# An eight-core macaron block: three key tiles scaled on ScalarE, one transposed sum moved ahead, score products and exponentials in another order

## The chip, the cores and the metric

The kernel runs on the eight cores of one Trainium2 chip. Each core computes 256 of the 2,048 rows of the output. The metric is the device time in microseconds of the slowest core. A program here is five streams of instructions, one for each engine (TensorE, VectorE, ScalarE, GpSimd, SyncE), written out in order by hand; they meet only through semaphores, so an instruction that waits holds up everything behind it on its engine.

## What is computed

```python
def _L0_attn_ref(x, W):
    scores = jnp.einsum('btd,bsd->bts', x, x) * scale
    probs = jax.nn.softmax(scores, axis=-1)
    vacuum_mask = probs < THRESH                      # 0.01
    vac_sum = jnp.where(vacuum_mask, probs, 0.0).sum(axis=-1, keepdims=True)
    casimir = jnp.einsum('btd,od->bto', jnp.broadcast_to(vac_sum, (B, T, D)), W)
    sparse_probs = jnp.where(vacuum_mask, 0.0, probs)
    sparse_probs = sparse_probs / (sparse_probs.sum(axis=-1, keepdims=True) + 1e-09)
    return jnp.einsum('bts,bsd->btd', sparse_probs, x) + casimir * 0.01
...
x = L0_attn_x                                         # (2, 1024, 128)
x = x + 0.5 * _L0_ffn_ref(_layernorm(x), ...)         # 4 experts, top 2 by a router
x = x + _L0_attn_ref(_layernorm(x), L0_attn_W)
x = x + 0.5 * _L0_ffn_ref(_layernorm(x), ...)
```

## The kernel before

Four cores share one batch of 1,024 tokens. A core holds all 1,024 tokens as eight tiles of 128 (`X`), its own two first. It runs the first expert layer over all eight tiles, since attention needs every token as a key, and the attention and the second expert layer for its own two tiles alone. Products split into rounded high and low parts run through both layers; the rest is full fp32, where one product is two instructions on TensorE.

The first expert layer goes by two chunks of four tiles. Most shares of a chunk are made transposed, gated and added up in `y_sum` on VectorE. `back` (L524) transposes such a sum with four TensorE instructions, and `residual` (L1080) adds it to `X`. The last two shares of the second chunk are made by rows: `rows_down` (L443) multiplies them on TensorE, and `residual_by_rows` (L1087) adds them tile by tile on VectorE. In the kernel before, `back(BACK_BASE, 1)`, the second chunk's, stands between the two `rows_down` of one unit.

Then comes attention. Its keys are in three parts: part 0 is tiles 0 to 3 (512 keys), part 1 is tiles 4 and 5, part END is tiles 6 and 7 (256 keys each). Each tile is normalised into `aN`: (X - mean) * rstd on VectorE (`normalise`, L927), except tiles 4 and 5, which ScalarE makes (`normalise_part1`, L759) as X * rstd + shift, with the shift -mean * rstd from `shift_of_norm` (L938) on VectorE. The powers for rstd are GpSimd's (`rstd`, L875). `normed_T` (L548) transposes a part into PSUM, and ScalarE copies it to `aT` (`aT_copy`, L767).

A score product is named by its part and the query tile: (c, q). TensorE makes them in `SCORE_ORDER`, ScalarE exponentiates in `EXP_ORDER` and leaves row sums; the exponential is one instruction and a second one reads its sum. VectorE adds them: `early_sum` the first two, `threshold` the third times 0.01. `keep` (L1149) then cuts a piece of a row of exponentials at the threshold and sums what is kept. Query tile 0 has pieces of 256, 256 and 512 keys, query tile 1 two of 512. Each piece is transposed (`kept_T`, L571), copied by ScalarE (`keptT_copy`, L776) and multiplied with `aN` (`attend`, L579). `full_sum`, `kept_sums`, `attention_vacuum` and `attention_out` (L1157 to L1189) finish one query tile's attention on VectorE in small steps; `att_small` counts these. `keep_warm` issues products of zeros. After attention each own tile is normalised, transposed (`x_T`) and goes through the second expert layer, first `own_ups`, to the end.

The order around the change is thus the written order of three streams: TensorE's from `back` to `own_ups(0)`, ScalarE's from `load_exp_table` to `load_gelu_table`, VectorE's from the four `normalise` steps to `attention_out(1)`.

Of the kernel before, what the change touches and what calls it, by code (L numbers as in the profile page):

```python
# [11 lines left out]
P = 128  # L12
# [8 lines left out]
OT = 2  # L21
# [13 lines left out]
def build(nc, data, out):  # L35
# [60 lines left out]
    WARM_FOR_MASK, WARM_FOR_COPY = 5, 2  # L96
# [29 lines left out]
    with ExitStack() as ctx:  # L126
# [30 lines left out]
        neg_mean_rstd = sb("neg_mean_rstd", [P, OT])  # L157
        c_exp, c_sum, y_shift = sb("c_exp", [P, E]), sb("c_sum", [P, 1]), sb("y_shift", [P, E])
        w_sum_all = sb("w_sum_all", [P, D])
# [9 lines left out]
        class Norm:  # L169
# [33 lines left out]
        Z_early, Z, Z_thresh, kept_sum, inv_Z, vac, vac_share, den, inv_den = (  # L203
            sb(n, [P, OT]) for n in ("Z_early", "Z", "Z_thresh", "kept_sum", "inv_Z", "vac", "vac_share", "den", "inv_den"))
# [14 lines left out]
        part1_done = sem("part1_done")  # L219
# [100 lines left out]
        SCORE_ORDER = [(0, q) for q in range(OT)] + [(c, q) for q in range(OT) for c in range(1, NPART)]  # L320
        EXP_ORDER = [(0, 0), (0, 1), (1, 0), (END, 0), (1, 1), (END, 1)]
# [64 lines left out]
        def _(pe):  # L386
# [161 lines left out]
            def normed_T(c):  # L548
# [91 lines left out]
            for c, q in SCORE_ORDER[:OT]:  # L640
                scores(c, q)
# [3 lines left out]
            for c, q in SCORE_ORDER[OT:]:  # L645
# [12 lines left out]
            attend(1, 1, N // 2, N - P)  # L658
            x_T(OWN_PART)
            attend(1, 1, N - P, N)  # L660
# [25 lines left out]
        def _(act):  # L686
# [72 lines left out]
            def normalise_part1():  # L759

                act.wait_ge(nmr_done, 1)
                first, n = PARTS[1]
                for t in range(first, first + n):
                    nc.scalar.activation(aN[:, t, :], X[:, t, :], ACT.Identity, bias=neg_mean_rstd[:, t - first:t - first + 1],
                                         scale=att_norm.rstd[:, t:t + 1]).then_inc(part1_done, 1)

            def aT_copy(c):  # L767
# [608 lines left out]
```

## Time and profile before

| | us |
|---|---|
| time, median of 3 runs (lowest, highest) | 91.46 (91.03, 91.62) |
| the profiled execution's own time | 92.05 |
| its slowest core's span (others 88.5 to 89.3) | 90.3 |
| TensorE busy | 84.5 (94%) |
| VectorE busy | 65.9 (73%) |
| ScalarE busy | 58.8 (65%) |
| GpSimd busy | 20.6 (23%) |

The profile is of one execution, on the core that took longest in it. Its span runs from the first to the last instruction, and the 1.8 us up to the execution's time lie around it. Times in the rows further down are counted from the span's start. In a row of the timeline, "x4" stands for four instructions of a kind merged into one row, with the time from the first's start to the last's end; what stands in brackets is how long the engine was idle before it and what ended that. PE is TensorE, DVE VectorE, ACT ScalarE, POOL GpSimd.

### The profile page before, as it was taken

What the parts mean: (1) busy time and instruction counts of PE and PEld (TensorE: products, weight loads), DVE (VectorE), ACT (ScalarE), POOL (GpSimd) and SP (SyncE); (2) the same over time, 40 slices, a digit from 0 to 9 for tenths busy, and PEclk for the clock granted to TensorE, in tenths of its full rate; (3) what the DMA queues carried; (4) which work ended last, traced back from release to release, by engine and by line L of the source; (5) the groups of instructions that cost most, each with busy time, mean ns of one, the idle gap of its engine ahead of it and who ended that gap; (6) DMA issues with size and microseconds to landing.
All of it is one profiled execution on the core that took longest, in us unless ns stands there. A gap on an engine that the chain in (4) does not pass through costs nothing.

```text
span 90.3 us, 1511 instructions; the slowest of 8 cores (88.5 to 90.3 us)
## 1 busy us (share of the span) xinstructions
PE 84.5 (94%) x498; PEld 71.8 (80%) x498; DVE 65.9 (73%) x225; ACT 58.8 (65%) x127; POOL 20.6 (23%) x33
## 2 busy tenths in 40 slices
PE   3999769999999999999999999999999999999990
PEld 3769568866878887877888899995679979999980
DVE  2375057979999898799998978998289871894241
ACT  0733299886979769696868664846875557839210
POOL 5060054280000068583241002207000201000000
PEclk9999999999999999999999999999999999999999
DMA  0979670004720004720000000000000000000001
GB/s 10 269 182 239 193 267 37 0 1 61 305 116 4 0 0 65 305 102 0 0 0 7 0 0 0 0 0 0 0 0 11 0 0 0 0 7 0 0 0 58
DMA packets 2719, 5.05 MB, mean 56 GB/s; under 512 B 536, under 2 KB 1432, under 8 KB 2456
## 3 DMA queue, kind: packets, MB, share of 16 engines
q1 hardware_dynamic: 2136, 4.56, 17.6%
q10 hardware_dynamic: 576, 0.41, 1.5%
q8 instruction: 4, 0.07, 0.3%
q14 instruction: 3, 0.02, 0.1%
HBM read 4.80 MB, written 0.16 MB: 55 GB/s over the span
## 4 chain that ended last, share of the span: by engine, by line
PE 74%; DMA 11%; DVE 7%; ACT 3%; SPq 1%; issue 1%
DMA w_raw<-data 11%; PE h_ps L413 9%; PE h_ps L407 8%; PE h_ps L410 8%; PE y_ps L448 8%; PE y_ps L487 7%; PE y_ps L489 6%; PE y_ps L488 6%; PE y_ps L484 4%; PE h_ps L427 3%; PE y_ps L586 2%; PE h_ps L576 2%; PE prep_ps L586 2%; DVE X L1108 2%; ACT expS L773 1%; DVE aN L930 1%
## 5 line engine op out<-in xcount | busy, mean ns | idle before, releaser
L1046 DVE TENSOR_TENSOR h_lo<-h_ps,h_hi 128x512 fp32r<-128x512 f32 x24 | 16.4, 684 | 2.2 <-ACT h_ps L711 1.9
L707 ACT ACTIVATE h_hi<-h_ps,w_in_sb 128x512 fp32r<-128x512 f32 x19 | 13.1, 691 | 6.0 <-PE h_ps L413 5.6
L711 ACT ACTIVATE h_ps<-h_ps,w_in_sb 128x512 f32<-128x512 f32 x24 | 15.8, 659 | 0.8 <-PE h_ps L413 0.8
L407 PE MATMUL h_ps<-xT_hi,w_hi 128*128 128x512 f32 (+1 forms) x40 | 14.8, 371 | 0.0
L413 PE MATMUL h_ps<-xT_lo,w_hi 128*128 128x512 f32 (+1 forms) x40 | 14.3, 356 | 0.0
L711 ACT ACTIVATE h_full<-h_ps,w_in_sb 128x256 f32<-128x256 f32 x26 | 10.5, 474 | 5.4 <-PE h_ps L413 5.4
L410 PE MATMUL h_ps<-xT_hi,w_lo 128*128 128x512 f32 (+1 forms) x40 | 13.9, 348 | 0.0
L448 PE MATMUL y_ps<-w_raw,h_full 128*128 128x128 f32 x88 | 11.0, 276 | 0.0
L448 PEld LDWEIGHTS y_ps<-w_raw,h_full 128*128 128x128 f32 x88 | 10.4, 192 | 0.1
L487 PE MATMUL y_ps<-h_hi,w_lo 128*128 128x512 f32 x24 | 9.9, 412 | 0.2 <-issue 0.2
L489 PE MATMUL y_ps<-h_hi,w_hi 128*128 128x512 f32 x24 | 9.5, 395 | 0.0
L488 PE MATMUL y_ps<-h_lo,w_hi 128*128 128x512 f32 x24 | 9.5, 395 | 0.0
L413 PEld LDWEIGHTS h_ps<-xT_lo,w_hi 128*128 128x128 f32 x40 | 7.5, 188 | 1.8 <-DVE xT_lo L951 0.7
L407 PEld LDWEIGHTS h_ps<-xT_hi,w_hi 128*128 128x128 f32 x40 | 7.5, 188 | 1.6 <-ACT xT_hi L688 0.4
L410 PEld LDWEIGHTS h_ps<-xT_hi,w_lo 128*128 128x128 f32 x40 | 7.5, 188 | 1.2
L860 POOL TENSOR_TENSOR w_lo<-w_in_sb,w_hi 128x512 fp32r<-128x512 f32 x3 | 3.9, 1285 | 18.5 <-DVE y_sum L1060 12.5
L878 POOL TENSOR_TENSOR ffn_rstd<-ffn_mean_var,neg_half 128x2 f32<-128x2 f32 (+2 forms) x5 | 3.7, 734 | 15.0 <-DVE ffn_mean_var L924 15.0
L598 PE MATMUL h_ps<-warm 128*128 128x512 f32 x13 | 5.3, 577 | 1.5 <-DVE warm L1197 1.5
L1108 DVE SCALAR_TENSOR_TENSOR X<-y_ps,row_gates,X 128x128 f32<-128x128 f32 x11 | 3.4, 344 | 4.0 <-PE y_ps L448 3.8
L865 POOL TENSOR_TENSOR w_lo<-w_raw,w_hi 128x512 fp32r<-128x512 f32 x4 | 5.1, 1290 | 2.9 <-DVE ffn_normed L930 2.5
L878 POOL TENSOR_TENSOR att_rstd<-att_mean_var,neg_half 128x1 f32<-128x1 f32 (+2 forms) x4 | 2.8, 705 | 12.3 <-DVE att_mean_var L924 12.3
L487 PEld LDWEIGHTS y_ps<-h_hi,w_lo 128*128 128x128 f32 x24 | 4.5, 188 | 1.3 <-issue 0.6
(159 smaller groups left out, 166.9 us busy)
## 6 DMA issues: line engine op xcount, KB each, us to landing
gate_all<-gate_dram SPq DMA_DIRECT2D x2, 1024.0 KB, 5.2
w_raw<-data SPq DMA_DIRECT2D x4, 256.0 KB, 10.3
w_in_sb<-data SPq DMA_DIRECT2D x3, 256.0 KB, 10.5
X<-data SPq DMA_DIRECT2D x2, 128.0 KB, 3.1
X<-data SPq DMA_DIRECT2D x1, 256.0 KB, 10.0
w_in_sb<-data ACTq DMA_DIRECT2D x1, 136.0 KB, 3.6
w_in_sb<-data ACTq DMA_DIRECT2D x1, 128.0 KB, 3.1
const_in<-data ACTq DMA_DIRECT2D x1, 70.0 KB, 9.7
```

The lines of the kernel that those rows point to most:

```text
L407: mm(ps, hi, hi_x, start=True, stop=False)
L410: mm(ps, lo, hi_x, start=False, stop=False)
L413: last = mm(ps, hi, lo_x, start=False, stop=True)
L448: last = mm(rows_ps(share, t), h_full[:, u % NBUF, i * n + t * P:i * n + (t + 1) * P], w2_raw[:, k, :], start=(k % HT == 0 and (t == 0 or ...
L487: mm(ps, w2_lo[:, k, :], hi, start=start, stop=False)
L488: mm(ps, w2_hi[:, k, :], lo, start=False, stop=False)
L489: last = mm(ps, w2_hi[:, k, :], hi, start=False, stop=stop)
L598: mm(h_ps[:, NBUF - 1, :], warm[:, 0:P], warm[:], start=True, stop=True)
L707: nc.scalar.activation(h_hi[:, b, cols], h_ps[:, b, cols], ACT.Gelu, bias=b1_col[:, k:k + 1])
L711: last = nc.scalar.activation(full[:, b, cols], h_ps[:, b, cols], ACT.Gelu, bias=b1_col[:, k:k + 1])
L878: gp.tensor_tensor(norm.rstd[:, t], norm.mean_var[:, t, 1], neg_half[:, t], ALU.pow).then_inc(norm.rstd_done, 1)
L1046: ve.tensor_tensor(h_lo[:, b, :], h_ps[:, b, :], h_hi[:, b, :], ALU.subtract).then_inc(h_lo_done, 1)
```

## The change

- ScalarE scales tiles 1 to 3 of part 0 ahead of its load of the exponentials' table (`scale_tiles(0, 1, 4)`); VectorE makes their shift and normalises tile 0 alone. `shift_of_norm` takes a part.
- TensorE issues `back(BACK_BASE, 1)` ahead of both `rows_down` of the unit.
- The score product (0, 1) moves from second place to behind the three of query tile 0; exponentials take the same order.
- `aT_copy` of parts 1 and END moves from ScalarE to VectorE, behind the last `normalise`.
- ScalarE copies the first transposed piece, `keptT_copy(0, 0)`, ahead of the last exponential (END, 1).
- On VectorE the third cut of tile 0 goes ahead of `early_sum(1)`, `full_sum(0)` goes behind the first cut of tile 1, and `full_sum(1)` behind `attention_out(0)` and its norm's start.
- The vacuum share is one instruction, kept_sum * inv_Z - 1, and the negative sign goes into the weight's row sum; a step of `kept_sums` and a wait less for each tile.
- Five warm products become two; in the second query tile's last piece four instructions instead of two stand behind the own tile's transpose.

```diff
-    WARM_FOR_MASK, WARM_FOR_COPY = 5, 2
+    WARM_FOR_MASK, WARM_FOR_COPY = 2, 2
...
-        SCORE_ORDER = [(0, q) for q in range(OT)] + [(c, q) for q in range(OT) for c in range(1, NPART)]
-        EXP_ORDER = [(0, 0), (0, 1), (1, 0), (END, 0), (1, 1), (END, 1)]
+        SCORE_ORDER = [(c, q) for q in range(OT) for c in range(NPART)]
+        EXP_ORDER = SCORE_ORDER
...
                 for t in range(n):
-                    if c == 1:
-                        pe.wait_ge(part1_done, t + 1)
+
+                    if c == 1 or c == 0 and t > 0:
+                        pe.wait_ge(scaled_by_act, first + t)
                     else:
-                        pe.wait_ge(att_norm.y_done, first + t + 1 - (OT if c == END else 0))
+                        pe.wait_ge(att_norm.y_done, t + 1 + (c == END))
...
                 pe.wait_ge(kept_done, piece_count(q, i))
+                if (q, i) == (0, OT):
+
+                    pe.wait_ge(exp_done, exp_count(0, 1))
...
+            back(BACK_BASE, 1)
             pe.wait_ge(h_gelu, BACK_UNIT + 1)
-            rows_down(BACK_UNIT, range(OT - 1))
-            back(BACK_BASE, 1)
-            rows_down(BACK_UNIT, range(OT - 1, OT))
+            rows_down(BACK_UNIT, range(OT))
...
-            for c, q in SCORE_ORDER[:OT]:
-                scores(c, q)
+            scores(0, 0)
             normed_T(1)
             W_row_sums()
             normed_T(END)
-            for c, q in SCORE_ORDER[OT:]:
+            for c, q in SCORE_ORDER[1:]:
                 scores(c, q)
...
-            attend(1, 1, N // 2, N - P)
+            attend(1, 1, N // 2, N - OT * P)
             x_T(OWN_PART)
-            attend(1, 1, N - P, N)
+            attend(1, 1, N - OT * P, N)
...
+            def scale_tiles(part, first, end):
+
+                act.wait_ge(nmr_done, part + 1)
+                for t in range(first, end):
+                    nc.scalar.activation(aN[:, t, :], X[:, t, :], ACT.Identity, bias=neg_mean_rstd[:, t:t + 1],
+                                         scale=att_norm.rstd[:, t:t + 1]).then_inc(scaled_by_act, 1)
...
+            scale_tiles(0, 1, PARTS[0][1])
             load_exp_table()
-            aT_copy(0)
-            normalise_part1()
-            exp(0, 0)
-            aT_copy(1)
-            exp(0, 1)
-            aT_copy(END)
-            exp(1, 0)
-            exp(END, 0)
-            exp(1, 1)
+            first_aT_copy()
+            scale_tiles(1, PARTS[1][0], PARTS[END][0])
+            for c, q in EXP_ORDER[:-1]:
+                exp(c, q)
+            keptT_copy(0, 0)
             exp(END, 1)
-            for q in range(OT):
-                for i in range(len(PIECES[q])):
-                    keptT_copy(q, i)
+            keptT_copy(0, 1)
+            keptT_copy(0, 2)
+            for i in range(len(PIECES[1])):
+                keptT_copy(1, i)
...
-            def shift_of_norm():
-
-                dve.wait_ge(att_norm.rstd_done, 2)
-                first, n = PARTS[1]
+            def shift_of_norm(part):
+
+                dve.wait_ge(att_norm.rstd_done, part + 1)
+                first, n = PARTS[part]
...
+            def aT_copy(c):
+
+
+                dve.wait_ge(aT_ps, c + 1)
+                ve.tensor_copy(aT[:, keys(c)], aT_ps_of(c)).then_inc(aT_done, 1)
...
-                ve.tensor_tensor(vac[:, one], Z[:, one], kept_sum[:, one], ALU.subtract).then_inc(att_small[q], 1)
+                ve.tensor_scalar(neg_vac_share[:, one], kept_sum[:, one], inv_Z[:, one], 1.0, ALU.mult,
+                                 ALU.subtract).then_inc(att_small[q], 1)
...
-                dve.wait_ge(att_small[q], 4)
-                ve.tensor_tensor(vac_share[:, one], vac[:, one], inv_Z[:, one], ALU.mult).then_inc(att_small[q], 1)
...
-            normalise(att_norm, aN, 1, *PARTS[0])
+            shift_of_norm(0)
+            normalise(att_norm, aN, 1, 0, 1)
...
                 normalise(att_norm, aN, c + 1, *ATT_NORMS[c])
+            aT_copy(1)
+            aT_copy(END)
             W_row_sum_copy()
             early_sum(0)
 
             threshold(0)
             keep(0, 0)
             keep(0, 1)
+            keep(0, 2)
             early_sum(1)
-            keep(0, 2)
             threshold(1)
+            keep(1, 0)
             full_sum(0)
-            keep(1, 0)
             kept_sums(0)
             attention_vacuum(0)
             keep(1, 1)
-            full_sum(1)
             attention_out(0)
             own_norm_start(0)
+            full_sum(1)
             kept_sums(1)
```

## Rows read from the trace of the kernel before

**Rows 1.** The chain that ended last, 61 to 67 us: start, us, what.

```profile
61.75 0.88 ACT aN L764 x2
...
64.51 0.70 PE y_ps L569 x2
65.21 0.43 PE h_ps L569 x2
...
66.07 0.59 PE y_ps L593 x5
```

**Rows 2.** Stretches: A:B, length, busy PE, PEld, DVE, ACT, POOL, granted clock, DMA share, GB/s.

```profile
61.20:63.40 2.20, 2.20 (x10) 1.19 (x9) 1.61 (x8) 1.63 (x5) 1.36 (x3) 1.00 0.00 0
```

**Rows 3.** Timeline, 56 to 62 us: start, us, engine, line, operation, out<-in, count, idle before.

```profile
56.59 1.50 PE L448 MATMUL y_ps<-w_raw,h_full 128*128 128x128 f32 x12
56.78 0.84 ACT L711 ACTIVATE h_full<-h_ps,w_in_sb 128x256 f32<-128x256 f32 x2 [0.56 <-PE h_ps L413]
56.86 0.69 DVE L1068 TENSOR_TENSOR y_sum<-y_sum,y_gated 128x512 f32<-128x512 f32 x1
57.47 1.11 DVE L930 TENSOR_SCALAR aN<-X,att_mean_var,att_rstd 128x128 f32<-128x128 f32 x4
57.64 1.28 ACT L692 ACT_TABLE_LOAD   x1
...
59.70 0.60 PE L559 MATMUL prep_ps<-ident,aN 128*128 128x128 f32 x4
...
60.13 1.06 PE L448 MATMUL h_ps<-w_raw,h_full 128*128 128x128 f32 x8
...
60.33 0.60 ACT L688 ACTIVATE aT<-prep_ps 128x512 f32<-128x512 f32 x1 [1.20 <-PE prep_ps L559]
...
61.23 0.35 DVE L1108 SCALAR_TENSOR_TENSOR X<-h_ps,row_gates,X 128x128 f32<-128x128 f32 x1
```

**Rows 4.** Timeline, 61.5 to 66.5 us.

```profile
61.52 1.45 PE L569 MATMUL h_ps<-aT 128*128 128x512 f32 x3
...
62.87 0.35 DVE L930 TENSOR_SCALAR aN<-X,att_mean_var,att_rstd 128x128 f32<-128x128 f32 x1 [0.17 <-POOL att_rstd L878]
...
64.07 0.39 ACT L688 ACTIVATE aT<-y_ps 128x256 f32<-128x256 f32 x1
64.40 0.38 ACT L773 ACTIVATE expS<-h_ps 128x256 f32<-128x256 f32 x1
...
65.25 0.38 ACT L773 ACTIVATE expS<-y_ps 128x256 f32<-128x256 f32 x1 [0.38 <-PE y_ps L569]
...
65.83 0.21 DVE L1146 TENSOR_SCALAR Z_thresh<-Z_part,Z_early 128x1 f32<-128x1 f32 x1 [0.77 <-ACT expS L773]
...
66.08 0.48 DVE L1153 SCALAR_TENSOR_TENSOR kept<-expS,Z_thresh 128x256 f32<-128x256 f32 x1
...
66.49 0.48 DVE L1153 SCALAR_TENSOR_TENSOR kept<-expS,Z_thresh 128x256 f32<-128x256 f32 x1
```

**Rows 5.** Timeline, 66.5 to 74 us.

```profile
66.63 0.84 PE L576 MATMUL h_ps<-ident,kept 128*128 128x128 f32 x4
...
67.64 0.21 DVE L1146 TENSOR_SCALAR Z_thresh<-Z_part,Z_early 128x1 f32<-128x1 f32 x1
...
68.03 0.73 DVE L1153 SCALAR_TENSOR_TENSOR kept<-expS,Z_thresh 128x512 f32<-128x512 f32 x1
...
69.60 0.75 DVE L1153 SCALAR_TENSOR_TENSOR kept<-expS,Z_thresh 128x512 f32<-128x512 f32 x1
...
70.67 0.35 DVE L1188 SCALAR_TENSOR_TENSOR X<-y_ps,inv_den,X 128x128 f32<-128x128 f32 x1
...
73.01 0.29 DVE L936 COPY own_xT<-y_ps 128x128 f32<-128x128 f32 x1 [0.16 <-PE y_ps L500]
73.34 0.35 DVE L1188 SCALAR_TENSOR_TENSOR X<-prep_ps,inv_den,X 128x128 f32<-128x128 f32 x1
```

**Rows 6.** Groups by shape, one line of VectorE: count | busy us, mean ns | idle before.

```profile
L951 DVE TENSOR_TENSOR xT_lo<-prep_ps,xT_hi 128x256 fp32r<-128x256 f32 x1 | 0.4, 425 | 0.4 <-ACT xT_hi L688 0.4
```

More of the change, by code:

```diff
@@ L156, in build @@
         before = sb("before", [P, E, E])
-        neg_mean_rstd = sb("neg_mean_rstd", [P, OT])
+        neg_mean_rstd = sb("neg_mean_rstd", [P, NT])
         c_exp, c_sum, y_shift = sb("c_exp", [P, E]), sb("c_sum", [P, 1]), sb("y_shift", [P, E])
-        w_sum_all = sb("w_sum_all", [P, D])
+        neg_w_sum = sb("neg_w_sum", [P, D])
         warm = sb("warm", [P, GW], F32R)
@@ L202, in build @@
         Z_part, kept_part = sb("Z_part", [P, OT, NPART]), sb("kept_part", [P, OT, NPART])
-        Z_early, Z, Z_thresh, kept_sum, inv_Z, vac, vac_share, den, inv_den = (
-            sb(n, [P, OT]) for n in ("Z_early", "Z", "Z_thresh", "kept_sum", "inv_Z", "vac", "vac_share", "den", "inv_den"))
+        Z_early, Z, Z_thresh, kept_sum, inv_Z, neg_vac_share, den, inv_den = (
+            sb(n, [P, OT]) for n in ("Z_early", "Z", "Z_thresh", "kept_sum", "inv_Z", "neg_vac_share", "den", "inv_den"))
         h_ps = ctx.enter_context(nc.psum_tensor("h_ps", [P, NBUF, GW], F32))
@@ L218, in build @@
         eps_group, nmr_done = sem("eps_group"), sem("nmr_done")
-        part1_done = sem("part1_done")
+        scaled_by_act = sem("scaled_by_act")
         wr_zero, wr_hi_done, wr_done = sem("wr_zero"), sem("wr_hi_done"), sem("wr_done")
@@ L757, in w2_split_hi, with first_aT_copy @@
                 copy(w2_hi[:, w2_tiles(e), :], w2_raw[:, w2_tiles(e), :]).then_inc(w2_hi_done, 1)
-            def normalise_part1():
-                act.wait_ge(nmr_done, 1)
-                first, n = PARTS[1]
[L763 to L767, printed above, removed]
-                act.wait_ge(aT_ps, c + 1)
-                copy(aT[:, keys(c)], aT_ps_of(c)).then_inc(aT_done, 1)
+            def scale_tiles(part, first, end):
[3 more added lines that the diff above has]
+                                         scale=att_norm.rstd[:, t:t + 1]).then_inc(scaled_by_act, 1)
+            def first_aT_copy():
+                act.wait_ge(aT_ps, 1)
+                copy(aT[:, keys(0)], aT_ps_of(0)).then_inc(aT_done, 1)
             def exp(c, q):
@@ L936, in first_own_copy @@
                 ve.tensor_copy(part_of(OWN_PART, own_xT), xT_ps_of(OWN_PART)).then_inc(own_xT_done, 1)
-            def shift_of_norm():
-                dve.wait_ge(att_norm.rstd_done, 2)
-                first, n = PARTS[1]
-                ve.scalar_tensor_tensor(out=neg_mean_rstd[:], in0=att_norm.mean_var[:, first:first + n, 0], scalar=-1.0,
+            def shift_of_norm(part):
+                dve.wait_ge(att_norm.rstd_done, part + 1)
+                first, n = PARTS[part]
+                ve.scalar_tensor_tensor(out=neg_mean_rstd[:, first:first + n], in0=att_norm.mean_var[:, first:first + n, 0], scalar=-1.0,
                                         in1=att_norm.rstd[:, first:first + n], op0=ALU.mult, op1=ALU.mult).then_inc(nmr_done, 1)
@@ L1179, in attention_vacuum @@
                 dve.wait_ge(w_sum_done, 1)
-                dve.wait_ge(att_small[q], 6)
-                ve.scalar_tensor_tensor(out=X[:, q, :], in0=w_sum_all[:], scalar=vac_share[:, q:q + 1], in1=X[:, q, :],
+                dve.wait_ge(att_small[q], 4)
+                ve.scalar_tensor_tensor(out=X[:, q, :], in0=neg_w_sum[:], scalar=neg_vac_share[:, q:q + 1], in1=X[:, q, :],
                                         op0=ALU.mult, op1=ALU.add).then_inc(att_vac, 1)
@@ L1185, in attention_out @@
                 dve.wait_ge(att_vac, q + 1)
-                dve.wait_ge(att_small[q], 7)
+                dve.wait_ge(att_small[q], 6)
                 dve.wait_ge(att_ps_done, q + 1)
@@ L1288, in _ @@
             norm_var(att_norm, end_tile, 1, end_tile)
-            shift_of_norm()
+            shift_of_norm(1)
             dve.wait_ge(gated, OWN_SHARE)
```

2 lines of the change are left out of this document (1 added, 1 removed).

## The prediction

> **What bounds the kernel now.** I read the page first, then the chain that ended last, then the timeline of 56 to 74 us engine by engine, the stretches with their granted clock, and the groups by shape for single prices. Up to 56 us and again from 73.4 us the chain is TensorE's products; every line that the change touches lies between. There it passes from engine to engine [rows 1]: ScalarE scales two key tiles (61.75), TensorE makes score products (64.51 and 65.21) and spins warm ones until VectorE's cut is there (66.07). So what counts is when each hand-over happens, not how busy an engine is. TensorE's granted clock is 1.00 there, its 2.4 GHz level [rows 2].
>
> Three facts of the timeline decide. TensorE has no slack around the second chunk's sum: the row add that starts at 61.23 waits for the last of its products, which end at 61.19 [rows 3]. ScalarE idles 1.20 us before the first key copy [rows 3]. And VectorE waits 0.77 us for the first threshold (65.83) and from then on has no such wait: second threshold at 67.64, cuts of the second query tile at 68.03 and 69.60, first attention add at 70.67 [rows 4, 5].
>
> **Front, 57 to 62 us.** Three of VectorE's four normalise steps leave. Four take 1.11 us, the last of them 0.35 [rows 3, 4], so they stand (1.11 - 0.35) / 3 = 0.25 apart and three are worth 0.76. The shift of four values comes in, about 0.03 of VectorE's time before its successor starts.
>
> The sum's four transposes move ahead of four product instructions. The sum is finished at 56.86 + 0.69 = 57.55. TensorE, with twelve instructions in 1.50 us and so 0.112 apart, is past the eight before the transposes at about 57.47. It sees VectorE's end 0.06 later (a cut from 66.08 for 0.48, its transposes at 66.63 [rows 4, 5]), that is at 57.61. So it idles, and with the restart of its pipeline everything behind is 0.20 later than now. The transposes themselves are through near 58.27 and the residual starts at 58.31, about 0.3 sooner. But the eight row products that VectorE wants next now stand behind the transposes and end at 59.16: a wait. And the last row products end at 61.19 + 0.20 = 61.39, so the add that waits for them starts at 61.43 instead of 61.23: the second wait. Behind it in VectorE's order stand the statistics of tiles 6 and 7 and the shift for tiles 4 and 5. VectorE's 0.76 us ends in these two waits, and from here all is **0.20 later**.
>
> ScalarE's three scalings: two took 0.88 [rows 1], so 0.40 apart and 0.48 for the last: from 57.63, when the shift is there, to 58.90. Load and warm-up were over at 60.33 - 1.20 = 59.13, which is 1.49 after the load's start; now at 58.92 + 1.49 = 60.41. The transposes that the first key copy needs end at 59.70 + 0.60 = 60.30 now, 60.50 then: the copy starts at 60.53 either way. ScalarE's extra work costs nothing, with 0.12 of the old idle time left as cover; were that gone, each 0.1 would delay the first score product by 0.1.
>
> Here a rule stands against the rows: the Trainium skill, ScalarE: Activation LUTs, section What ACT_TABLE_LOAD costs, counts a drain of about 1.38 us on top of 1.28 for each switch; by it the load would outrun its cover. In this trace the load starts 0.02 after the gelu before it (56.78 + 0.84) and takes 1.28 [rows 3]: the trace disagrees. By the trace the step adds nothing; by the rule it would add some 0.45 more to the end, an estimate (the second rival).
>
> **Scores, 61 to 67 us.** The first product runs from 61.2 to 62.3, ScalarE scales tiles 4 and 5 from 61.95 to 62.83. Their transposes no longer queue behind a second long product; they wait for the scaling and end at 63.21. VectorE normalises tile 7 at 63.06 (62.87 now) and then copies both pairs out of PSUM. Such a copy of 128x256 on VectorE isn't in the trace. It lies between the 128x128 copy (0.29, at 73.01) and the 128x256 cut (0.48); I take the 0.425 of the subtraction that reads 128x256 from PSUM [rows 4 to 6], nearest in size and source. So 63.32 to 63.75, and after tile 7's transposes 63.83 to 64.26. The vacuum's weight copy and the early sum behind them are done by 65.2, before they are needed. Score products of the first query tile: from 63.80, and from 64.31 for 0.70 [rows 1] to 65.01. That is 0.20 earlier than now, and so are the exponential (65.05 for 65.25) and, 0.58 behind its start, the **first threshold: 65.63 for 65.83** [rows 4]. Cuts follow at 65.88, 66.29 and 66.70 (0.25 behind it, then 0.41 apart).
>
> Behind the first tile's products now stands the 512-key product of the second, two instructions 0.43 apart (three in 1.45 from 61.52, of which 0.59 for the last alone), and two 256-key products of 0.43 each when nothing is waited for [rows 1, 4]. TensorE is through at 64.85 + 0.86 + 0.43 + 0.43 = 66.57. Three warm products fewer, 0.12 each (0.59 for five [rows 1]), save 0.35; with the two left it comes to the first cut's transposes at **66.81, now 66.63** [rows 5]. The cut was ready for them at 66.42: TensorE has become the last to arrive. They end at 67.19.
>
> Now ScalarE's order bites: the copy of this piece stands ahead of the last exponential. The copy starts at 67.23, the exponential 0.32 after it (64.07 to 64.40 [rows 4]) at 67.55, and with the same 0.58 the **second threshold comes at 68.13, now 67.64**. VectorE is through with the third cut (0.73) and the early sum at 67.52 and idles 0.6 us where it never paused. The wait of the third piece's transposes for an exponential (of 65.91 to 66.6) is over long before they are issued and costs nothing.
>
> **Cuts and tail, 68 to 74 us.** From threshold to cut it is 0.25 (65.83 to 66.08) where the full sum in between made it 0.39: first cut of the second tile at 68.38, now 68.03. From there to the second cut it was 1.57; the full sum, now behind, adds 0.26 (two small dependent steps), the vacuum's two small steps made one take off 0.07: 70.14, now 69.60. The first attention add comes 0.76 behind (a cut and its sum) instead of 1.07, having lost the second full sum: 70.90, now 70.67. Its norm on VectorE and POOL follows as before, so the own tile's transpose is 0.25 later, at 72.90. The second cut's transposes (70.95), ScalarE's copy of them (71.64 to 72.24) and the products go in a row; four of the last eight instructions now stand behind the own tile's transpose instead of two, and end at 73.68. The second attention add follows at 73.74, now 73.34 [rows 5]. From there no step changes. No DMA moves, SP's queue holds none of it, and POOL's powers only follow VectorE.
>
> **Sum**, as steps of lateness against now: +0.20 (row add at 61.43), -0.40 to the first threshold (-0.20), +0.69 to the second (+0.49), -0.14 to the first cut of the second tile (+0.35), +0.19 to its second cut (+0.54), -0.14 in the tail: **+0.40** at the second attention add, and so at the end. The profiled execution took 92.05 us and becomes 92.45; 91.46 is the median of the runs, and with it the forecast is 91.86, said as 91.9.
>
> **Rivals.**
> *The exponential isn't late* (ends not slower). Place: the last exponential behind the first piece's copy. If TensorE came to those transposes 0.6 us sooner, the second threshold would follow the early sum at 67.52, the cuts come at 67.8 and 69.5, and the end 0.1 earlier than now: 91.35. It is linear; from 0.4 us sooner on the change isn't slower. For it: two copies at the lower bound of 0.29 give 0.13 each. Against it: the score products alone hold TensorE until 66.57.
> *The table load loses its cover.* If ScalarE were ready for the first key copy 1.3 us later, as if the load took twice its row, the first product would end at 63.6, the transposes of tiles 4 to 7 some 0.45 later, and all behind: 92.3. For it only that the load now follows three scalings; against it its row. By the drain rule of the Trainium skill (ScalarE: Activation LUTs, What ACT_TABLE_LOAD costs) it would be this case.
> *The clock falls.* Three warm products fewer, and idle of up to 0.4 us near 62.3 and 70.7. At 1.2 GHz the 2.5 us of TensorE's work from 64.31 to 66.81 could double: beyond 93. Against it: 1.00 even where weights were loaded for only 1.19 us of 2.20 [rows 2].
> *A real gain.* VectorE's 0.76 us is all that the change frees ahead of the scores, less than 1%; the spread of runs would have to add to it.
>
> **Numbers.** Forecast 0.73, exponential not late 0.14, table load 0.06, clock 0.04, real gain 0.03 (and 0.01 of spread to the faster side). The forecast's own range runs from +0.15 (both copies at 0.29) to +0.75 (the cover gone too): 91.6 to 92.2. The runs shown differ by 0.6 us, and the first two rivals reach to 91.35 and 92.3, and the lowest run is 0.4 under the median, so the range is 91.0 to 92.4. About 1% (0.9 us) is what a measurement of this kernel can tell from no change: faster 0.04, within 1% 0.86, slower 0.10 (the clock, half of the table load, the forecast's upper tail).
>
> **What would show it.** The last row add at 61.4; the first key copy at 60.5 right behind its transposes; the first threshold near 65.6; the first cut's transposes near 66.8 with no wait for VectorE; an idle VectorE ahead of the second threshold, released by ScalarE's exponential; the second cut near 70.1. A second threshold at 67.5 without a wait, or a first key copy that waits for ScalarE, would make the prediction wrong in that step.

## The result and the profile after

The changed kernel takes 91.91 us (median of 22 runs) and the kernel before, on the same chip, 91.34 us (22 runs). The ratio is 1.0059 with a 95% interval of 1.0037 to 1.0081: **slower by 0.6%**, about 0.5 us, and within the 1% that the prediction called no change. Ratios and their intervals are estimated from fast runs alone, those in which no die lagged at a lower clock, so a ratio need not be the quotient of the medians beside it.

| | before | after |
|---|---|---|
| time, median | 91.34 | 91.91 |
| the profiled execution's own time | 92.05 | 92.01 |
| its slowest core's span | 90.3 | 90.2 |

The profiled executions don't show the 0.5 us in their totals. The page of the kernel after begins:

```profile
span 90.2 us, 1505 instructions; the slowest of 8 cores (89.4 to 90.2 us)
```

The reason is where an execution stands when the changed stretch begins. The second chunk's last addition to `y_sum` started at 56.86 in the profile before [rows 3] and at 56.30 in the one after; over the cores of all the traces it lies between 54.9 and 56.9, and no edit touches anything ahead of it. From here on I therefore measure from the start of that addition. On this ruler the eight cores of one trace agree within 0.02 us at every moment of the tables and within 0.05 to 0.13 at the end, and the end of the kernel lies 33.40 behind the addition before the change and 33.91 after it: **0.51 us later**, which is what the timed runs say. The table gives medians over the eight cores; the forecast column is the prediction's times less 56.86, and its end is 33.40 + 0.40.

| us behind the start of the last `y_sum` addition | before | forecast | after |
|---|---|---|---|
| first key copy (ScalarE) | 3.47 | 3.67 | 3.66 |
| last row add (VectorE) | 4.37 | 4.57 | 4.56 |
| first threshold | 8.97 | 8.77 | 8.76 |
| transposes of the first cut (TensorE) | 9.77 | 9.95 | 9.93 |
| second threshold | 10.78 | 11.27 | 11.21 |
| first cut of the second tile | 11.16 | 11.52 | 11.61 |
| second cut of the second tile | 12.73 | 13.28 | 13.39 |
| first attention add | 13.81 | 14.04 | 14.11 |
| second attention add | 16.47 | 16.88 | 17.03 |
| end | 33.40 | 33.80 | 33.91 |

The timeline of the kernel after, 56 to 62 us, is the counterpart of [rows 3]:

```profile
56.30 0.69 DVE L1067 TENSOR_TENSOR y_sum<-y_sum,y_gated 128x512 f32<-128x512 f32 x1
...
57.04 0.42 PEld L532 LDWEIGHTS y_ps<-ident,y_sum 128*128 128x128 f32 x4 [0.16 <-DVE y_sum L1067]
...
57.10 1.26 ACT L765 ACTIVATE aN<-X,neg_mean_rstd,att_rstd 128x128 f32<-128x128 f32 x3
...
57.81 0.69 DVE L1083 SCALAR_TENSOR_TENSOR X<-y_ps,X 128x512 f32<-128x512 f32 x1 [0.49 <-PE y_ps L532]
58.38 1.28 ACT L694 ACT_TABLE_LOAD   x1
58.71 0.61 DVE L1107 SCALAR_TENSOR_TENSOR X<-y_ps,row_gates,X 128x128 f32<-128x128 f32 x2 [0.20 <-PE y_ps L448]
...
59.32 0.60 PE L560 MATMUL prep_ps<-ident,aN 128*128 128x128 f32 x4
...
59.67 0.20 ACT L694 ACTIVATE exp_warm<-ones 128x1 f32<-128x1 f32 x1
...
59.96 0.60 ACT L690 ACTIVATE aT<-prep_ps 128x512 f32<-128x512 f32 x1
...
60.86 0.35 DVE L1107 SCALAR_TENSOR_TENSOR X<-h_ps,row_gates,X 128x128 f32<-128x128 f32 x1 [0.23 <-PE h_ps L448]
```

TensorE now waits for the sum (0.16), and VectorE meets three waits for TensorE (0.49, 0.20, 0.23): the 0.76 us taken off it ahead of them lengthen the waits and don't bring the last row add forward. The last row add waits for products that come 0.2 later. ScalarE's load starts 0.02 behind its scalings (57.10 + 1.26) and is over with the warm-up at 59.87; the key copy starts at 59.96 behind the transposes' end at 59.92, not behind ScalarE.

The same timeline from 62 to 74 us answers [rows 4, 5]:

```profile
62.75 0.93 DVE L1140 COPY aT<-y_ps 128x256 f32<-128x256 f32 x2
...
65.05 0.21 DVE L1151 TENSOR_SCALAR Z_thresh<-Z_part,Z_early 128x1 f32<-128x1 f32 x1 [0.43 <-ACT expS L774]
...
66.23 0.60 PE L580 MATMUL h_ps<-ident,kept 128*128 128x128 f32 x4
...
66.65 0.38 ACT L690 ACTIVATE keptT<-h_ps 128x256 f32<-128x256 f32 x1 [0.27 <-PE h_ps L580]
...
66.93 0.38 ACT L774 ACTIVATE expS<-prep_ps 128x256 f32<-128x256 f32 x1
...
67.50 0.21 DVE L1151 TENSOR_SCALAR Z_thresh<-Z_part,Z_early 128x1 f32<-128x1 f32 x1 [0.56 <-ACT expS L774]
...
67.91 0.75 DVE L1158 SCALAR_TENSOR_TENSOR kept<-expS,Z_thresh 128x512 f32<-128x512 f32 x1 [0.19 <-DVE Z_thresh L1151]
...
69.69 0.75 DVE L1158 SCALAR_TENSOR_TENSOR kept<-expS,Z_thresh 128x512 f32<-128x512 f32 x1
...
70.41 0.35 DVE L1192 SCALAR_TENSOR_TENSOR X<-y_ps,inv_den,X 128x128 f32<-128x128 f32 x1
...
72.58 0.61 PE L590 MATMUL prep_ps<-aN,keptT 128*128 128x128 f32 x4
...
73.33 0.35 DVE L1192 SCALAR_TENSOR_TENSOR X<-prep_ps,inv_den,X 128x128 f32<-128x128 f32 x1 [0.25 <-PE prep_ps L590]
```

The wait ahead of the first threshold has shrunk (0.43, it was 0.77), and a new one of 0.56 stands ahead of the second, released by ScalarE's exponential, which starts behind the copy of the first piece. A second, smaller gap wasn't foreseen: 0.19 idle between that threshold and the cut behind it. The chain that ended last, cut to 66 to 68 us (start, us, what), passes through all of it; DVEq is VectorE's sequencer, here the wait's release, and "issue" is time in which an engine waits for nothing that the profile shows:

```profile
66.16 0.24 PE y_ps L597 x2
66.39 0.23 PE h_ps L580 x2
66.63 0.02 issue
66.65 0.38 ACT keptT L690
67.03 0.37 ACT expS L774 x2
67.41 0.03 issue
67.43 0.02 DVEq L1150
67.45 0.05 issue
67.50 0.22 DVE Z_thresh L1151
67.73 0.18 issue
67.91 0.75 DVE kept L1158
```

TensorE's granted clock is 1.00, its 2.4 GHz level, in the two stretches where it has less to do or fewer warm products than before (columns as in [rows 2]):

```profile
60.60:62.80 2.20, 1.92 (x9) 0.87 (x8) 1.57 (x9) 1.42 (x4) 1.31 (x3) 1.00 0.00 0
65.30:67.40 2.10, 2.08 (x14) 1.77 (x14) 1.65 (x7) 1.80 (x8) 0.00 (x0) 1.00 0.00 0
```

### The profile page after: what moved, and what is told of

Read it like the earlier page. It is cut to its first block, busy times and chain, and to the rows that moved or that the text cites. A ratio compares the mean times of both kernels' runs of the same rounds, so it can differ in the third digit from the quotient of the medians.

```text
span 90.2 us, 1505 instructions; the slowest of 8 cores (89.4 to 90.2 us)
## 1 busy us (share of the span) xinstructions
PE 85.2 (94%) x495; PEld 71.5 (79%) x495; DVE 65.6 (73%) x223; ACT 59.1 (66%) x128; POOL 20.5 (23%) x33
## 3 DMA queue, kind: packets, MB, share of 16 engines
q1 hardware_dynamic: 2136, 4.56, 17.9%
## 4 chain that ended last, share of the span: by engine, by line
PE 84%; DMA 5%; DVE 5%; ACT 1%; issue 1%; SPq 0%; DVEq 0%
PE y_ps L448 11%; PE h_ps L413 10%; PE h_ps L407 10%; PE h_ps L410 10%; PE y_ps L487 7%; PE y_ps L489 6%; PE y_ps L488 6%; DMA X<-data 5%; PE y_ps L484 4%; PE h_ps L427 3%; PE h_ps L570 2%; PE prep_ps L590 2%; DVE kept L1158 2%; PE y_ps L560 1%; PE prep_ps L500 1%
## 5 line engine op out<-in xcount | busy, mean ns | idle before, releaser
L602 PE MATMUL h_ps<-warm 128*128 128x512 f32 x13 | 5.8, 611 | 1.5 <-DVE warm L1201 1.5
L602 PEld LDWEIGHTS h_ps<-warm 128*128 128x128 f32 x13 | 3.8, 310 | 2.3 <-DVE warm L1201 1.5
```

What stands on the lines that cost most here:

```text
L602: mm(h_ps[:, NBUF - 1, :], warm[:, 0:P], warm[:], start=True, stop=True)
```

## The experiments

The theory: the change loses 0.2 us where the sum moves ahead of the row products, wins 0.4 up to the first threshold through VectorE's copies, loses more than that again because the last exponential comes late, and loses the rest in the tail. The rivals were that the late exponential doesn't matter because something else ends as late, and that the table load costs something. Ten kernels undo or isolate single parts; two more ask about the gap of 0.19. All moments are on the ruler above, medians over eight cores.

| kernel | first threshold | first cut's transposes | second threshold | second cut | first attention add | second | end | end against after |
|---|---|---|---|---|---|---|---|---|
| before | 8.97 | 9.77 | 10.78 | 12.73 | 13.81 | 16.47 | 33.40 | -0.51 |
| after | 8.76 | 9.93 | 11.21 | 13.39 | 14.11 | 17.03 | 33.91 | |
| e1 last exponential first | 8.76 | 9.93 | 10.69 | 12.74 | 13.92 | 16.84 | 33.73 | -0.18 |
| e2 sum's place as before | 8.56 | 9.74 | 11.02 | 13.20 | 13.92 | 16.84 | 33.71 | -0.20 |
| e3 full sum in the idle time | 8.76 | 9.93 | 11.21 | 12.99 | 13.96 | 16.88 | 33.77 | -0.14 |
| e4 no warm products | 8.76 | 9.70 | 10.97 | 13.16 | 13.87 | 16.79 | 33.67 | -0.24 |
| e5 before, sum moved alone | 9.16 | 9.96 | 10.97 | 12.93 | 14.00 | 16.67 | 33.58 | -0.33 |
| e6 score product second again | 8.79 | 9.59 | 10.92 | 13.10 | 13.82 | 16.75 | 33.63 | -0.28 |
| e7 e1, e2 and e3 together | 8.56 | 9.74 | 10.65 | 12.43 | 13.73 | 16.65 | 33.53 | -0.38 |
| e8 e7 and the old split | 8.56 | 9.74 | 10.65 | 12.43 | 13.73 | 16.42 | 33.36 | -0.55 |
| e9 e8, third piece early | 8.56 | 9.50 | 10.65 | 12.43 | 13.46 | 16.11 | 33.06 | -0.85 |
| e10 before, scaling alone | 8.97 | 9.77 | 10.78 | 12.74 | 13.81 | 16.48 | 33.41 | -0.50 |
| e11 after, a step far ahead | 8.76 | 9.93 | 11.57 | 13.60 | 14.32 | 17.24 | 34.09 | +0.18 |
| e12 after, a step next to it | 8.75 | 9.93 | 11.57 | 13.60 | 14.32 | 17.24 | 34.13 | +0.22 |

**e1: the last exponential ahead of the first piece's copy.**

```diff
-            keptT_copy(0, 0)
             exp(END, 1)
+            keptT_copy(0, 0)
```

> The changed kernel, but ScalarE makes the last exponential (END, 1) ahead of the first piece's copy again. Theory: VectorE's wait of 0.56 us for the second threshold comes from this order. The last score product is there 9.9 us after the start of the second chunk's last addition, so the second threshold comes at about +10.7 (changed kernel: +11.2) and the wait is under 0.1 us; the first copy comes 0.13 later, which holds TensorE's attend, so only about 0.2 us of the 0.5 reach the end: 0.2 us faster than the changed kernel, still 0.3 slower than the kernel before. Rival (the copy order is harmless, the late score product (0, 1) alone delays the threshold): the threshold stays at +11.1 to +11.2 and the end where it is.

Measured: 91.55 us beside 91.35 for the kernel before, ratio 1.0035 (1.0010 to 1.0060); the end comes 0.18 sooner than after. The timeline of this kernel has no wait ahead of the second threshold, and a new one at the first attention add:

```profile
66.63 0.21 DVE L1151 TENSOR_SCALAR Z_thresh<-Z_part,Z_early 128x1 f32<-128x1 f32 x1
...
69.87 0.35 DVE L1192 SCALAR_TENSOR_TENSOR X<-y_ps,inv_den,X 128x128 f32<-128x128 f32 x1 [0.42 <-PE y_ps L590]
```

So the late exponential is on the path: moving it frees the threshold by 0.52 and the second cut by 0.65. Only 0.18 of that reaches the end, because TensorE's products of the first tile are the next to be late.

**e2: the sum's transposes between the row products again.**

```diff
-            back(BACK_BASE, 1)
             pe.wait_ge(h_gelu, BACK_UNIT + 1)
-            rows_down(BACK_UNIT, range(OT))
+            rows_down(BACK_UNIT, range(OT - 1))
+            back(BACK_BASE, 1)
+            rows_down(BACK_UNIT, range(OT - 1, OT))
```

> The changed kernel, but the second chunk's sum is transposed between the two row products again. Theory: moving it ahead costs 0.20 us, because TensorE idles for the sum and the last row add waits for TensorE; so the last row add comes at +4.37 instead of +4.56 us after the start of the last addition, all behind it 0.19 earlier, the end 0.2 us faster than the changed kernel. Rival (VectorE's earlier residual is worth what TensorE's idling costs): no change, or slower by up to 0.1.

Measured: 91.77 us beside 91.35, ratio 1.0055 (1.0028 to 1.0081). On the ruler every moment from the last row add (4.37) to the end is 0.19 to 0.20 sooner. The timed medians don't separate it from the kernel after, since the interval is wider than the 0.2%.

**e5: the opposite, the kernel before with the sum moved ahead alone.**

```diff
-            pe.wait_ge(h_gelu, BACK_UNIT + 1)
-            rows_down(BACK_UNIT, range(OT - 1))
             back(BACK_BASE, 1)
-            rows_down(BACK_UNIT, range(OT - 1, OT))
+            pe.wait_ge(h_gelu, BACK_UNIT + 1)
+            rows_down(BACK_UNIT, range(OT))
```

> The kernel before, with one part of the change alone: the second chunk's sum is transposed ahead of both row products. Theory: 0.19 to 0.20 us slower than the kernel before, all of it at the last row add (+4.56 us after the start of the last addition, +4.37 before), and VectorE, which still normalises four tiles, starts the residual no sooner than now (+1.77). Rival: faster, since the residual's transposes are there sooner.

Measured: 91.59 us beside 91.03, ratio 1.0025 (0.9988 to 1.0063); end +0.18 against before, and its timeline has the add waiting for the row products as the kernel after has:

```profile
57.89 0.68 DVE L1083 SCALAR_TENSOR_TENSOR X<-y_ps,X 128x512 f32<-128x512 f32 x1
...
60.81 0.35 DVE L1107 SCALAR_TENSOR_TENSOR X<-h_ps,row_gates,X 128x128 f32<-128x128 f32 x1 [0.24 <-PE h_ps L448]
```

One detail missed: the residual came 0.13 sooner than before (1.64 against 1.77), where I had it unmoved. VectorE's last normalise step runs from 1.38 to 1.72 in both kernels, and here the residual starts before its end; the sum's transposes end at 1.66 before and at 1.40 here. So in the kernel before it was the transposes that the residual had waited for, and not VectorE's steps. e2 and e5 agree: the early sum costs 0.2 and buys nothing, since what waits for it isn't late.

**e3: the full sum into the idle time ahead of the second threshold.**

```diff
             early_sum(1)
+            full_sum(0)
             threshold(1)
             keep(1, 0)
-            full_sum(0)
```

> The changed kernel, but the full sum of query tile 0 stands ahead of the second threshold, in VectorE's idle time there, instead of behind the first cut of query tile 1. Theory: it costs nothing there and the second cut of query tile 1 comes 0.27 us earlier (+13.1 for +13.39); the first attention add then waits for TensorE, so the end gains only 0.1. Rival (the place of the full sum is what made the change slower): the end gains the full 0.27. The step from the second threshold to the cut (0.40 us in the changed kernel, 0.25 at the first threshold) shows whether its extra 0.16 stays when another step precedes the threshold.

Measured: 91.69 us beside 91.35, ratio 1.0027 (0.9998 to 1.0055); end -0.14 as expected, but the second cut 0.40 sooner, more than the two small steps can give. The rows of this kernel show why:

```profile
67.59 0.21 DVE L1151 TENSOR_SCALAR Z_thresh<-Z_part,Z_early 128x1 f32<-128x1 f32 x1 [0.29 <-ACT expS L774]
...
67.84 0.75 DVE L1158 SCALAR_TENSOR_TENSOR kept<-expS,Z_thresh 128x512 f32<-128x512 f32 x1
...
70.34 0.35 DVE L1192 SCALAR_TENSOR_TENSOR X<-y_ps,inv_den,X 128x128 f32<-128x128 f32 x1 [0.22 <-PE y_ps L590]
```

From threshold to cut it is 0.25 again, as the prediction had it, and the gap of 0.19 is gone. And again TensorE's products catch the gain at the first attention add (0.22).

**e4: the two warm products ahead of the cuts' transposes left out.**

```diff
-    WARM_FOR_MASK, WARM_FOR_COPY = 2, 2
+    WARM_FOR_MASK, WARM_FOR_COPY = 0, 2
```

> The changed kernel without the two warm products ahead of the first cut's transposes. Theory: TensorE is the last to arrive there, so each 0.12 us product is on the path: transposes at +9.70 instead of +9.93, the second threshold at +10.97 instead of +11.20, the end 0.23 us faster; the granted clock stays at 1.00. Rival (the clock needs them): the granted clock falls below 1.00 and the end is later. Rival (VectorE's cut is what TensorE waits for): transposes at +9.55 to +9.93 with no change at the end.

Measured: 91.68 us beside 91.35, ratio 1.0037 (1.0023 to 1.0051); the transposes come 0.23 sooner, the end 0.24, and the granted clock stays at 1.00. TensorE is the last to arrive at these transposes, so two products of zeros there are pure delay.

**e6: the score product of the second query tile in second place again.**

```diff
-        SCORE_ORDER = [(c, q) for q in range(OT) for c in range(NPART)]
+        SCORE_ORDER = [(0, 0), (0, 1)] + [(c, q) for q in range(OT) for c in range(1, NPART)]
...
             scores(0, 0)
+            scores(0, 1)
...
-            for c, q in SCORE_ORDER[1:]:
+            for c, q in SCORE_ORDER[2:]:
```

> The changed kernel, but the 512-key product (0, 1) and its exponential stand in second place again; the two key copies stay on VectorE and the last exponential stays behind the first copy. Theory: the first threshold hardly moves (+8.75 to +8.8), since VectorE's copies and not the product's place brought it forward; TensorE reaches the first cut's transposes as soon as the cut is there (+9.6 for +9.93), so the second threshold comes at about +10.9 and the end gains 0.3 us. Rival (the product's place is what brought the first threshold forward): first threshold at +8.95 as in the kernel before, and the end gains 0.1 or less.

Measured: 91.46 us beside 91.03, ratio 1.0030 (1.0006 to 1.0054). The first threshold stays at 8.79 (after: 8.76), so the 0.4 us up to it don't come from the product's new place. By elimination they come from VectorE's copies, since e10 below finds the scalings worth nothing; no kernel here moves the copies alone. With the product back, TensorE is ready for the first cut's transposes before the cut, and VectorE is what they wait for:

```profile
65.42 0.84 PE L580 MATMUL h_ps<-ident,kept 128*128 128x128 f32 x4 [0.32 <-DVE kept L1159]
```

The end is 0.28 sooner. Putting the product behind the threshold's products only filled TensorE at the wrong time.

**e7: e1, e2 and e3 together.** Its edits are the three diffs above.

> The changed kernel with three undone at once: the sum's transposes between the row products, the last exponential ahead of the first copy, and the full sum ahead of the second threshold. Theory: 0.20 + 0.2 + 0.1 or somewhat more, since the second and third both free the second cut: 0.5 to 0.7 us faster than the changed kernel, so equal to the kernel before or up to 0.15 us faster. Rival (they overlap because TensorE's attend products bind): 0.3 us faster, still slower than the kernel before.

Measured: 91.48 us beside 91.03, ratio 1.0041 (1.0022 to 1.0060); end -0.38 against after. I expected -0.5 to -0.7, so this missed. The timed runs and the ruler don't quite agree here: the interval puts this kernel 0.20 to 0.55 us behind the one before, the ruler 0.13, and no run shows where the rest lies. The second threshold and cut are now 0.13 and 0.30 ahead of the kernel before, but both attention adds wait for TensorE:

```profile
70.13 0.35 DVE L1193 SCALAR_TENSOR_TENSOR X<-y_ps,inv_den,X 128x128 f32<-128x128 f32 x1 [0.55 <-PE y_ps L590]
...
73.05 0.35 DVE L1193 SCALAR_TENSOR_TENSOR X<-prep_ps,inv_den,X 128x128 f32<-128x128 f32 x1 [0.25 <-PE prep_ps L590]
```

The own tile's copy is as early as before (16.11 against 16.15), yet the second attention add is 0.18 later. What stands between them is the split of the last products, which the change had altered.

**e8: e7 with the old split of the last products.**

```diff
-            attend(1, 1, N // 2, N - OT * P)
+            attend(1, 1, N // 2, N - P)
             x_T(OWN_PART)
-            attend(1, 1, N - OT * P, N)
+            attend(1, 1, N - P, N)
```

> The three undone edits of the combined kernel, and the last piece's products split again as in the kernel before (two product instructions instead of four behind the own tile's transpose). In the combined kernel the own tile's copy was as early as in the kernel before (+16.11 for +16.15 us after the start of the last addition), but its last attend product 0.18 later (+16.24 for +16.06) and the end 0.13 later. Theory: the two moved instructions are that remainder: the last product at +16.0, the second attention add at +16.4 to +16.5 instead of +16.65, the end at +33.3 to +33.4, equal to the kernel before. Rival (the later first add or VectorE's small steps hold the second add): no change at the end.

Measured: 91.79 us beside 91.69 for the kernel before, ratio 0.9999 (0.9977 to 1.0022). The second attention add comes 0.23 sooner than in e7 and the end 0.17; the wait at that add is gone:

```profile
72.87 0.35 DVE L1193 SCALAR_TENSOR_TENSOR X<-prep_ps,inv_den,X 128x128 f32<-128x128 f32 x1
```

This closes the account: from after to e8 it is 0.38 + 0.17 = 0.55 us, and what is left of the change (scaling, copies on VectorE, the order of score products, fewer warm products, one small step less) is worth 0.04 us against before on the ruler. The timed interval, some 0.2 us to either side, can't tell that from nothing.

**e9: e8 with the first tile's third piece transposed ahead of the first piece's products, the second full sum back, and no warm products there.**

```diff
-    WARM_FOR_MASK, WARM_FOR_COPY = 2, 2
+    WARM_FOR_MASK, WARM_FOR_COPY = 0, 2
...
-            attend(0, 0)
             kept_T(0, 2)
+            attend(0, 0)
             attend(0, 1)
...
+            full_sum(1)
             attention_out(0)
             own_norm_start(0)
-            full_sum(1)
```

> The kernel with all four undone, and TensorE transposes the third piece of query tile 0 ahead of its first attend products, the second full sum stands ahead of the first attention add again, and no warm products precede the first cut. Theory: once the second threshold isn't late, ScalarE's copy of the third piece binds the first attention add through TensorE's order; the add then comes at +13.4 to +13.5 us (+13.73 in the combined kernel, +13.81 in the kernel before), the second at +16.2, the end at +33.1: 0.3 us faster than the kernel before. Rival (VectorE's cuts bind the add): add at +13.7, end within 0.1 of the kernel before.

Measured: 91.43 us beside 91.69, ratio 0.9977 (0.9956 to 0.9998); the end is 0.34 sooner than before. It takes up the wait that e1, e3 and e7 had run into:

```profile
70.05 0.35 DVE L1193 SCALAR_TENSOR_TENSOR X<-y_ps,inv_den,X 128x128 f32<-128x128 f32 x1
```

It is the only version here that beats both kernels: the one before by 0.23% in the timed runs. Its three edits aren't separated by a run.

**e10: the kernel before with ScalarE's scaling of tiles 1 to 3 alone** (the tiles' counting and the shift per part as in the change).

```diff
+            scale_tiles(0, 1, PARTS[0][1])
             load_exp_table()
             aT_copy(0)
-            normalise_part1()
+            scale_tiles(1, PARTS[1][0], PARTS[END][0])
...
-            normalise(att_norm, aN, 1, *PARTS[0])
+            shift_of_norm(0)
+            normalise(att_norm, aN, 1, 0, 1)
```

> The kernel before, with one part alone: ScalarE scales tiles 1 to 3 ahead of its table load, VectorE normalises tile 0. Theory: worth nothing. The residual comes 0.07 earlier (+1.70 us after the start of the last addition), the last row add still waits for TensorE (+4.37), the first key copy still waits for the transposes (+3.47), the end is unchanged (+33.4). Rival (VectorE's 0.76 us was on the path): last row add and end up to 0.7 earlier. Rival (the table load pushes the key copy): key copy and end later.

Measured: 91.62 us beside 91.69, ratio 0.9993 (0.9975 to 1.0012); end +0.01. VectorE's 0.76 us turns into a wait at the next step, and the table load, now behind the scalings, takes its usual time:

```profile
58.25 0.69 DVE L1084 SCALAR_TENSOR_TENSOR X<-y_ps,X 128x512 f32<-128x512 f32 x1 [0.75 <-PE y_ps L532]
58.57 1.28 ACT L692 ACT_TABLE_LOAD   x1
...
59.86 0.20 ACT L692 ACTIVATE exp_warm<-ones 128x1 f32<-128x1 f32 x1
59.97 0.58 ACT L688 ACTIVATE aT<-prep_ps 128x512 f32<-128x512 f32 x1
```

I had the residual 0.07 sooner; it stayed at 1.77. The chain that ended last in the kernel before does run through the four normalise steps and the residual behind them:

```profile
57.55 1.03 DVE aN L930 x4
58.63 0.70 DVE X L1084
```

Yet taking three of the four steps away brought nothing forward. The timeline of the kernel before has the sum's transposes end at 57.92 + 0.60 = 58.52, and it is they that set the residual's start:

```profile
57.92 0.60 PE L532 MATMUL y_ps<-ident,y_sum 128*128 128x128 f32 x4
```

A chain names one releaser at each step; here a second engine arrived within a tenth of a microsecond of it. The part of the change that its title names first does nothing to the time.

**e11 and e12: where does the gap of 0.19 sit?** One more step of VectorE, a fill of a 128x1 tile that nothing reads, in e11 far ahead of the second threshold, in e12 right before its wait.

```diff
             W_row_sum_copy()
+            ve.memset(pad[:], 0.0)
             early_sum(0)
```

```diff
             early_sum(1)
+            ve.memset(pad[:], 0.0)
             threshold(1)
```

> The changed kernel with one more small VectorE step (a fill of 128x1 that nothing reads), ahead of the first early sum, in idle time. In question: from the second threshold to the cut behind it the changed kernel takes 0.40 us, from the first threshold 0.25, and with the full sum ahead of the second threshold 0.25 again. Theory (it hangs on the place of the instruction in VectorE's stream): one instruction more far ahead moves that place and the step shrinks to 0.25, or the extra shows elsewhere. Rival (it hangs on what stands directly ahead of the threshold, or on the wait there): 0.40 stays. All else as in the changed kernel, the end within 0.2 of +33.9.

> The changed kernel with the same small step between the second early sum and the second threshold. Theory (place in the stream): 0.25 us as with one step far ahead. Rival (what stands directly ahead): 0.25 here but 0.40 with the step far ahead. If both keep 0.40, it is the wait of VectorE itself. The second threshold stays at +11.2.

Measured, one time each, too few to compare: 92.05 and 91.95 us beside 92.74. In both, the second threshold itself now starts late, at 11.57 instead of 11.21, and the cut follows it at 0.25; the expectation that e12's threshold would stay at 11.2 missed. The chain of e11 (start, us, what) has the gap ahead of the threshold:

```profile
67.29 0.02 DVEq L1151
67.31 0.41 issue
67.72 0.23 DVE Z_thresh L1152
67.95 0.02 issue
67.97 0.76 DVE kept L1159 x2
```

So the gap hangs neither on the cut nor on its data: one instruction more ahead, wherever it stands, moves it by one instruction. It is a place in VectorE's stream. The records of the transfers point to one. The core's queue 14 brings instructions in pieces of 8,192 bytes, and in every trace one of them falls into this stretch (medians over the cores). No record names the queue's engine; that it is VectorE's is inferred from e3, whose only edit is on VectorE and which moves the transfer from 12.28 to 10.14.

```
             release of the    transfer of    late start behind
             last wait before  instructions   that wait
after        11.14             12.28          the second step, 0.47 behind the release
e2           10.95             12.08          the same, 0.47
e4           10.90             12.03          the same, 0.47
e6           10.85             12.02          the same, 0.47
e1           10.49             11.63          the same, 0.47, VectorE busy until 0.06 before
e11, e12     11.14             12.34, 12.24   the first step, 0.43
before        9.76             10.91          none: VectorE busy with earlier steps
e5, e10       9.95, 9.76       11.08, 10.96   none, the same
e3           11.14             10.14          none
e7, e8, e9   10.57             9.95 to 9.93   none
```

Where the late start is there, the transfer begins 1.1 to 1.2 us behind the wait's release, and so some 0.7 us after the late step has started: the step doesn't wait for that transfer. In before, e5 and e10 the transfer begins as far behind the release, but VectorE is busy meanwhile. Where two steps more stand ahead of the wait (e3, e7 to e9), the transfer begins before the wait is over and nothing starts late.

## Why the prediction held, and where it was off

**The figure and the change.** The forecast was 91.9 and +0.40; measured were 91.91 and +0.51 (the timed medians: +0.57). That the figure meets the median to 0.01 is chance: the kernel before came out at 91.34 here, 0.12 under the median that I started from, and the change was larger than my sum by about as much. The range of 91.0 to 92.4 and the forecast of a change within 1% held.

**The row products: +0.20, measured +0.19.** The step held, e2 and e5 show it from both sides (0.20 and 0.18). The residual came 0.06 later than forecast (57.81 - 56.30 = 1.51, forecast 58.31 - 56.86 = 1.45), and the wait of the add behind it absorbed that.

**VectorE's 0.76 us: nothing, measured 0.01.** e10 shows it alone.

**ScalarE's scalings and the table load: nothing, measured nothing.** ScalarE was ready 0.09 before the key copy's start (59.87 and 59.96), where I had 0.12. The rule of the Trainium skill, ScalarE: Activation LUTs, section What ACT_TABLE_LOAD costs, of a drain of some 1.38 us on top of the load, doesn't agree with this trace: behind a gelu as behind a scaling the load starts 0.02 later, lasts 1.28, and the next instruction follows at once (58.57 + 1.28 and 59.86 in e10). The rival that rested on it fell.

**To the first threshold: -0.40, measured -0.40.** The two copies took 0.93 us with the wait between them, so the 0.425 taken for one was about right. e6 shows that the order of the products doesn't make the gain, which leaves the copies.

**To the second threshold: +0.69, measured +0.64.** The mechanism was the one described: TensorE last at the transposes (0.27 of idle on ScalarE ahead of the copy), copy before exponential, 0.56 of idle on VectorE. e1 takes it away, so the rival in which the exponential isn't late fell.

**To the first cut of the second tile: -0.14, measured +0.02.** This is the term that was mis-sized. I took 0.25 from threshold to cut, as at the first threshold (65.05 to 65.30 after); here it took 0.40, because the cut is the step that starts 0.47 behind the release of the wait. In the kernel before that place falls where VectorE is busy, and [rows 5] couldn't show it. By e3 the 0.25 is right where the place is out of the way.

**To the second cut: +0.19, measured +0.21**, as forecast.

**The tail: -0.14, measured -0.10.** The first attention add came out at +0.30 (forecast +0.23) and the second at +0.56. The four products behind the own tile's transpose were in the forecast's working, with 0.06 from their end to the add; it took 0.14 (72.58 + 0.61 = 73.19 to 73.33). I hadn't seen that this split is worth 0.17 us by itself, as e8 shows: the forecast carried it inside a term that was negative in sum.

**What the single undoings add up to.** e1, e2, e3, e4 and e6 give back 0.14 to 0.28 each, 1.04 together, twice what was lost. They overlap: e4 and e6 both free TensorE ahead of the same transposes, and e1 and e3 end in the same wait for TensorE at the first attention add (0.42 and 0.22), as e7 does (0.55). The account closes only in the joint kernels, e7 and e8.

**The clock and the gain.** The clock stayed at 1.00 in these stretches, in e4 too, so that rival fell. A real gain didn't come either: what e8 keeps of the change is worth 0.04 us.

What is open: why the place costs 0.43 to 0.47. That it goes with the transfer of instructions is seen in all seven kernels that have it. In e3 and in e7 to e9 the transfer came earlier and the gap was gone; in e11 and e12 the gap moved one step ahead and the transfer stayed. What the engine does in that time no row shows.

## What to carry to other kernels

Time taken off an engine that waits a little later for another one only lengthens that wait: look for the next wait on the same engine before counting the gain. When an instruction is put ahead of another in one engine's stream, price the one put back by who waits for it; here a copy of 0.38 us put ahead of an exponential cost half a microsecond at the threshold, 0.18 of it at the end. A step on the chain that ended last is worth its time only up to the arrival of the next engine: look how late that one is. And undo the parts together as well as singly, since single undoings end in the same next wait and their sum says little.

## What was not expected of the hardware

A step of VectorE at one place of its stream started 0.43 to 0.47 us behind the release of the wait before it, where the usual step follows a wait's release by 0.07 (67.43 to 67.50). It cost 0.16 us at the second tile's cut in the kernel after and 0.36 at the threshold in e11 and e12. The Trainium skill, Runtime: NRT & Kernel Launch, section Instruction fetch mechanics, says that each engine's sequencer fetches its stream in blocks of 16 KiB through a queue of its own and that crossing a block's border is mostly hidden. The transfers seen here go with that, but for their size of 8,192 bytes. If the place is such a border, which is argued and not shown, its crossing was hidden in before, where VectorE still had steps in hand, and not where a wait had just run it empty.
